# Two message-passing rounds and a filter convolution on one core: eight gather slots from half 48 on, first-round additions two halves later, three sum banks, five one-hot buffers

## The edit

The number of gather slots goes from four to eight for the halves from 48 on; the four new slots lie in the part of the accumulator buffer (`buf_x` in the first round, `buf_a` in the second) that holds the raw rows, and their first use waits for the sums of the raw half that lay there. A fifth one-hot buffer is added; in the first round one-hots are built two halves ahead, in the second three as before. In the first round the sums rotate over three PSUM banks in place of two, and up to half 147 the additions of a half are made two halves later. The first clear of `buf_x` between the rounds waits for the last sums of the first round too. In the last 24 iterations of the first round the chunk is turned behind both halves of the iteration, not between them. `x1_stage` and `dst_bc` are moved out of the new slots, and TensorE's branch for wide windows gets loops over the slots.

```diff
-GATHER_SLOTS = 4
+FIRST_SLOTS, GATHER_SLOTS = 4, 8
+MORE_SLOTS_AT = 48
...
+        fifth_hot = sb("fifth_hot", [P, HALF_TILES, WINDOW])
...
-            spare[:, at:at + half_cols], spare[:, at + half_cols:at + 2 * half_cols])]
+            spare[:, at:at + half_cols], spare[:, at + half_cols:at + 2 * half_cols],
+            *(spare[:, i * half_cols:(i + 1) * half_cols] for i in range(GATHER_SLOTS - FIRST_SLOTS)))]
...
-        hots = [onehot[:, 0], onehot[:, 1]] + spare_hots
+        hots = [onehot[:, 0], onehot[:, 1]] + spare_hots + [fifth_hot[:, :, :]]
...
-        sum_banks = 2 * (ps_b[3], ps_a[0][:, WIDE:2 * WIDE])
+        sum_banks = [(ps_b[3], ps_a[0][:, WIDE:2 * WIDE]), (ps_b[3], ps_a[0][:, WIDE:2 * WIDE], ps_b[0])]
...
-        AHEAD = 3
+        AHEAD = (2, 3)
...
+        def slot_of(half):
+            return half % (GATHER_SLOTS if half >= MORE_SLOTS_AT else FIRST_SLOTS)
+
+        def uses(p, slot, half):
+            return sum(slot_of(k) == slot for k in range(2 * RAW_ITERS[p], half + 1))
...
                 for half in range(2 * RAW_ITERS[p], 2 * ITERS):
-                    h = half % GATHER_SLOTS
-                    if half >= 2 * RAW_ITERS[p] + GATHER_SLOTS:
-                        pool.wait_ge(s_agg[p], half + (1 - 2 * RAW_ITERS[p] - GATHER_SLOTS))
+                    h = slot_of(half)
+                    if h >= FIRST_SLOTS and uses(p, h, half) == 1:
+                        pool.wait_ge(s_raw_agg, RAW_BEFORE[p] // HALF_TILES + h - FIRST_SLOTS + 1)
+                    elif uses(p, h, half) > 1:
+                        last_use = max(k for k in range(half) if slot_of(k) == h)
+                        pool.wait_ge(s_agg[p], last_use + (1 - 2 * RAW_ITERS[p]))
...
                     pool.wait_ge(s_raw_agg, 2 * RAW_ITERS[0])
+                    pool.wait_ge(s_agg[0], 2 * (ITERS - RAW_ITERS[0]))
                     nc.gpsimd.memset(buf_x[:, 0:RAW_TILES * P], 0.0).then_inc(s_clear, 1)
...
+                later = p == 0 and not beyond and k < 2 * CHUNK_ITERS
...
-                for j in range(0 if summed else 1 if closing else 2):
-                    accumulate(p, acc, r, h, j, bases, 2 * u + h)
+                if later and r > RAW_ITERS[p]:
+                    for j in range(2):
+                        accumulate(p, acc, r - 1, h, j, earlier, banks[(k - 2) % len(banks)])
+                if later and k == 2 * CHUNK_ITERS - 1:
+                    for j in range(2):
+                        accumulate(p, acc, r, 0, j, bases, banks[(k - 1) % len(banks)])
+                if not later or k == 2 * CHUNK_ITERS - 1:
+                    for j in range(0 if summed else 1 if closing else 2):
+                        accumulate(p, acc, r, h, j, bases, bank)
...
-                        pe.wait_ge(s_acc[p], r2 * 8 + (4 * u + 2 * h - 4 * RAW_ITERS[p] + 6))
+                        pe.wait_ge(s_acc[p], k * 2 + ((4 if len(banks) == 3 else 6) - 4 * RAW_ITERS[p]))
...
                     for r in range(CHUNK_ITERS, ITERS):
-                        aggregate(0, r // 2, r % 2, 0, False)
+                        for h in range(2):
+                            aggregate_half(0, 2 * r + h, False)
                         pe.wait_ge(s_acc[0], (r - RAW_ITERS[0]) * 4 + SUMS)
                         turn_nodes(TURNED + r - CHUNK_ITERS, r - CHUNK_ITERS, buf_a)
-                        aggregate(0, r // 2, r % 2, 1, False)
```

More of the change, by code:

```diff
@@ L45 @@
 MSG_COLS = 20 * 512
-COLS = TILES + GATHER_SLOTS * HALF_TILES
+COLS = TILES + FIRST_SLOTS * HALF_TILES
 LAST_TILES = -(-E // P) - (TILES - HALF_TILES)
@@ L100 @@
 assert 0 < LAST_TILES <= GROUP_TILES
+assert MORE_SLOTS_AT % GATHER_SLOTS == 0 and GATHER_SLOTS == 2 * FIRST_SLOTS and (2 * ITERS) % FIRST_SLOTS == 0
 assert ITERS % 2 == 0 and all(end % 2 == 0 for end in PART_ENDS) and CHUNK_ITERS % 2 == 0
@@ L222, in gnn_program @@
         place_stage = work[:, SLOTS * TD + 3 * HOT:SLOTS * TD + 3 * HOT + 2 * HALF_TILES].rearrange("p (h t) -> p h t", h=2)
-        x1_stage = buf_a[:, 2 * WIDE:3 * WIDE]
+        x1_stage = buf_a[:, 9 * WIDE:10 * WIDE]
         rows_in = buf_a[:, 2 * WIDE:2 * WIDE + STEP_SLOTS * GROUP_TILES * ROW].rearrange("p (q t n) -> p q t n", q=STEP_SLOTS, t=GROUP_TILES)
@@ L229, in gnn_program @@
                   for i in range(4)]
-        dst_bc = buf_a[:, 0:COLS_HALF].bitcast(i16).rearrange("p (h n) -> p h n", h=2)
+        dst_bc = buf_a[:, 5632 + P:5632 + P + COLS_HALF].bitcast(i16).rearrange("p (h n) -> p h n", h=2)
         h_win = buf_a[:, 7168:7680].rearrange("p (h j n) -> p h j n", h=2, j=2)
@@ L266, in gnn_program @@
         ps_w = [ps_a[1][:, j * WIDE:(j + 1) * WIDE] for j in range(2)]
-        sum_banks = 2 * (ps_b[3], ps_a[0][:, WIDE:2 * WIDE])
-        ps_sums = [[bank[:, j * WINDOW:(j + 1) * WINDOW] for j in range(2)] for bank in sum_banks]
+        sum_banks = [(ps_b[3], ps_a[0][:, WIDE:2 * WIDE]), (ps_b[3], ps_a[0][:, WIDE:2 * WIDE], ps_b[0])]
+        ps_sums = [[[bank[:, j * WINDOW:(j + 1) * WINDOW] for j in range(2)] for bank in two_or_three] for two_or_three in sum_banks]
         lanes = ps_a[2][:, 0:2 * HOT].rearrange("p (j n) -> p j n", j=2)
@@ L353, in rows_out, with gathers @@
             return ((each if stores is None else stores) + (1 + rnd * each)) * 16
[L355 to L361, removed]
+        def slot_of(half):
+            return half % (GATHER_SLOTS if half >= MORE_SLOTS_AT else FIRST_SLOTS)
+        def uses(p, slot, half):
+            return sum(slot_of(k) == slot for k in range(2 * RAW_ITERS[p], half + 1))
+        def gathers(p, slot, j, used, closing):
+            missing = GROUP_TILES - LAST_TILES if j == 0 else GROUP_TILES
+            before = uses(0, slot, 2 * ITERS - 1) * GROUP_TILES - (missing if slot == slot_of(2 * ITERS - 1) else 0)
+            return (used * GROUP_TILES - (missing if closing else 0) + p * before) * 16
         def raw_tile(p, k):
@@ L1069, in step_table, with accumulate @@
                         link(nc.vector.memset(window_at[:, first + STEPS_IN[i]:first + n], FAR))
-            def accumulate(p, acc, r, h, j, bases, slot):
+            def accumulate(p, acc, r, h, j, bases, bank):
                 g = (r - RAW_ITERS[p]) * 4 + (2 * h + j)
@@ L1076, in accumulate @@
                 at = acc[:, ds(bases[2 * h + j], WINDOW)]
-                nc.vector.tensor_tensor(at, at, ps_sums[slot][j], ALU.add).then_inc(s_acc[p], 1)
+                nc.vector.tensor_tensor(at, at, bank[j], ALU.add).then_inc(s_acc[p], 1)
             def beyond_window(p, acc, r, h):
@@ L1228, in raw_beyond, with round_half @@
                         keep_places(half // 2, half % 2, half)
-            def round_half(p, acc, r, u, h, i, bases, beyond):
+            def round_half(p, acc, r, u, h, i, bases, beyond, earlier=None):
                 k = r * 2 + h
+                banks = ps_sums[0 if beyond else 1 - p]
+                bank = banks[h if beyond else k % len(banks)]
+                later = p == 0 and not beyond and k < 2 * CHUNK_ITERS
                 t = None if beyond else raw_tile(p, k - 2)
@@ L1238, in round_half @@
                     ranked = ranked_with(p, k)
-                    if k + AHEAD < 2 * ITERS:
-                        build_onehot(p, k + AHEAD, (2 * u + h + AHEAD) % 4)
+                    if k + AHEAD[p] < 2 * ITERS:
+                        build_onehot(p, k + AHEAD[p], (k + AHEAD[p]) % len(hots))
                     if t is not None:
@@ L1245, in round_half @@
                     if p == 1 and k == 2 * ITERS - 1:
-                        accumulate(p, acc, r, h, 0, bases, 2 * u + h)
+                        accumulate(p, acc, r, h, 0, bases, bank)
                         last_y()
@@ L1267, in round_half @@
                         message_raw(p, t)
-                    if raw_half(p, k - 4) is not None:
-                        accumulate_raw(p, acc, raw_half(p, k - 4), (k + 1 - 2 * RAW_ITERS[p]) * 2)
+                    behind = 2 if later else 0
+                    if raw_half(p, k - 4 - behind) is not None:
+                        accumulate_raw(p, acc, raw_half(p, k - 4 - behind), (k + 1 - behind - 2 * RAW_ITERS[p]) * 2)
                     if p == 1:
@@ L1288, in round_loop, with round_rows @@
                         round_half(p, acc, r, r % 2, h, i, bases, beyond)
+            def round_rows(p, acc, first, end):
+                bases = None
+                for r in range(first, end):
+                    earlier, bases = bases, load_bases(r)
+                    for h in range(2):
+                        round_half(p, acc, r, r % 2, h, None, bases, False, earlier)
             def hots_ahead(p):
-                for half in range(2 * RAW_ITERS[p], 2 * RAW_ITERS[p] + AHEAD):
-                    build_onehot(p, half, half % GATHER_SLOTS)
+                for half in range(2 * RAW_ITERS[p], 2 * RAW_ITERS[p] + AHEAD[p]):
+                    build_onehot(p, half, half % len(hots))
             def count_beyond():
@@ L1304, in count_round @@
                 hots_ahead(0)
```

(62 more changed lines are left out.)

## The program it belongs to

```python
def _round(x, w, b, gamma, beta, src, dst, etype):      # twice, with w1.. and w2..
    h = relu(_bn(x, gamma, beta))
    h = einsum('nd,od->no', h, w) + b                   # (N, 5*128)
    msg = h.reshape(N, 5, 128)[src, etype]              # one row per edge
    return segment_sum(msg, dst, num_segments=N)

x = _layernorm(x + (_round(_round(x, ...), ...) + x))
h = x @ W_in
W_ij = (ssp(f_ij @ Wf1 + bf1) @ Wf2 + bf2) * f_ij_cutoff
out = segment_sum(h[dst] * W_ij, src, num_segments=N)
x = _layernorm(x + ssp(out @ Wo1 + bo1) @ Wo2 + bo2)
```

## Where the time went without the edit

| | value |
|---|---|
| time, median of 3 | 6353.35 us (6352.54 to 6353.49) |
| profiled execution | 6355.58 us, span 6353.7 us |
| mean granted TensorE clock | 0.729 of full speed |
| GpSimd (POOL) busy | 4600.9 us (72%) |
| TensorE (PE) busy | 4104.3 us (65%) |
| VectorE (DVE) busy | 3957.4 us (62%) |
| ScalarE (ACT) busy | 1405.4 us (22%) |

### Profiler output for the unedited kernel

The page is one execution under the profiler, slowest core; times in us unless marked ns, Lnnn a source line. Parts: engine busy times, 40 slices in busy tenths (PEclk is TensorE's granted clock), DMA queues, the critical chain, the costliest instruction groups (busy, mean ns, idle before and its releaser), DMA issues. The chain is left out here.

```text
span 6353.7 us, 77049 instructions
## 1 busy us (share of the span) xinstructions
PE 4104.3 (65%) x22648; PEld 3340.6 (53%) x22648; DVE 3957.4 (62%) x7203; ACT 1405.4 (22%) x3513; POOL 4600.9 (72%) x4789
## 2 busy tenths in 40 slices
PE   7454545444444755454444555677778999899887
PEld 4343334333333444333333444566657888788786
DVE  6665444443333788777666666644446777777688
ACT  4000000000000200000000000455555555555404
POOL 5777777777777777777777777677777777777704
PEclk9666555555555866555555566878779999999999
DMA  9111111111222611111111233333336777677686
GB/s 347 59 53 53 52 53 52 53 52 54 66 66 74 240 53 53 53 52 53 52 53 53 79 92 92 110 109 111 110 111 219 234 227 228 219 235 225 198 289 204
DMA packets 448917, 760.19 MB, mean 120 GB/s; under 512 B 106558, under 2 KB 208512, under 8 KB 447778
## 3 DMA queue, kind: packets, MB, share of 16 engines
q1 hardware_dynamic: 297924, 433.80, 21.9%
q0 software_dynamic: 150592, 321.58, 16.3%
HBM read 542.21 MB, written 212.75 MB: 119 GB/s over the span
## 5 line engine op out<-in xcount | busy, mean ns | idle before, releaser
L604 POOL DMA_INDIRECT edge_rows<-messages,msg_idx x1472 | 1406.5, 955 | 448.5 <-issue 448.5
L1730 PE MATMUL banks<-onehot,edge_rows 128*128 128x128 f32 x2944 | 667.9, 398 | 890.7 <-DMA edge_rows<-messages,msg_idx 890.4
L1730 PEld LDWEIGHTS banks<-onehot,edge_rows 128*128 128x128 f32 x2944 | 573.1, 290 | 1001.3 <-DMA edge_rows<-messages,msg_idx 1001.1
L665 POOL DMA_INDIRECT sorted_rows<-edge_rows,msg_idx x784 | 757.9, 967 | 262.1 <-issue 229.0
L665 POOL DMA_INDIRECT sorted_rows<-buf_a,msg_idx x784 | 757.7, 966 | 239.0 <-issue 233.6
L604 POOL DMA_INDIRECT buf_a<-messages,msg_idx x747 | 711.9, 953 | 234.3 <-issue 227.3
L604 POOL DMA_INDIRECT buf_x<-messages,msg_idx x747 | 716.0, 958 | 227.5 <-issue 227.3
L1850 PE MATMUL banks<-work,buf_a 128*128 128x128 f32 x5640 | 699.5, 280 | 132.1 <-DVE work L1432 89.5
L1850 PEld LDWEIGHTS banks<-work,buf_a 128*128 128x128 f32 x5640 | 662.4, 194 | 159.2 <-issue 121.2
L1077 DVE TENSOR_TENSOR buf_a<-buf_a,banks 128x128 f32 x371 | 107.0, 288 | 998.7 <-PE banks L1730 961.1
L1730 PE MATMUL banks<-x_onehot,buf_x 128*128 128x128 f32 x1494 | 361.0, 418 | 509.1 <-DMA buf_x<-messages,msg_idx 473.6
(11 more groups left out here) (212 smaller groups left out, 7123.4 us busy)
## 6 DMA issues: line engine op xcount, KB each, us to landing
buf_a<-sorted_rows SPq DMA_DIRECT2D x705, 288.0 KB
messages<-work SPq DMA_DIRECT2D x196, 320.0 KB, 3.5
buf_a<-dst_rows SPq DMA_DIRECT2D x198, 256.0 KB
buf_a<-in_attr SPq DMA_DIRECT2D x198, 128.0 KB
buf_a<-h_in SPq DMA_DIRECT2D x396, 64.0 KB
edge_rows<-messages,msg_idx POOLq DMA_INDIRECT x1472, 2.5
sorted_rows<-edge_rows,msg_idx POOLq DMA_INDIRECT x784
sorted_rows<-buf_a,msg_idx POOLq DMA_INDIRECT x784
```

The lines of the kernel that those rows point to most:

```text
L604: nc.gpsimd.indirect_dma_start(gathered[p][h][:, t, :], None, source, bass.IndirectOffsetOnAxis(ap=msg_idx[:, half * HALF_TILES + t:half * ...
L665: nc.gpsimd.indirect_dma_start(sorted_rows, bass.IndirectOffsetOnAxis(ap=places[:, column:column + 1], axis=0), msg_halves[2 * u + h][:, t ...
L1730: last = nc.tensor.matmul(ps_sums[slot][j], rows_in_group[:, t, :], hot[:, j * GROUP_TILES + t, :], start=(t == 0), stop=(t == tiles - 1))
```

## On the chip

The kernel needs nearly the same time, 0.16% more.

| | before | after |
|---|---|---|
| time, median | 6353.48 us (6350.13 to 6359.62) | 6362.92 us (6360.32 to 6368.73) |
| ratio, after to before | | 1.0016, 95% interval 1.0011 to 1.0021 |
| span of the profiled execution | 6353.7 us | 6361.4 us |
| POOL busy | 4600.9 us | 4607.5 us |
| mean granted TensorE clock | 0.729 | 0.720 |

The changed kernel is slower by 9.4 us, less than 0.2% but clear of the noise, where 1 us was forecast and 6359 us was the upper bound.

A forecast was written before the change was run, and what follows sets the result against it. The prediction took GpSimd's issue of indirect gathers to bound both rounds, with only the handover on the path: 6353.35 + 0 + 1.0 = 6354.3 us, between 6350 and 6359, with a chance of 0.92 for within 0.2%.

The forecast's parts named there:

- GpSimd's issue bounds both rounds and no gather waits for a slot: Both gather rounds: bound by GpSimd's issue of indirect gathers, idle time all "issue", 0.305 us each; no removed waits, 0 us.
- more slots, buffers and banks gain nothing: Both rounds: eight slots, fifth one-hot buffer, third bank and later additions only give slack to engines behind GpSimd; 0 us.
- 1486 gathers: First round: its gathers were said to fill 170.8 to about 2043 us at close to 1.26 us each.
- the term of 0 us for the rounds: Both gather rounds: no gather is removed and none gets longer or shorter, so the change there is 0 us.
- neither duration nor gap depends on the slot: Gathers on GpSimd: 952 ns each and 0.305 us between them were taken to stay as they are; 0 us.
- The row that the prediction rested on: Profile row of the gathers before the change: 952 ns in the middle, 903.2 us of issue idle over 2964 gathers.
- The clear's wait for the last sums: Handover between rounds: the clear waits until 2046.85, ends near 2055.9, before the first raw gather at 2056.96; delay of 4 us covered.
- The turn behind both halves: End of first round: turn of four blocks, 1.06 us, pushes the counts, the copy awaiting them and the second transform; 1.0 us.
- The rest of the span: Behind the gathers: the end of the second round and the convolution keep their order, 0 us.
- The strongest way to a slower kernel: VectorE late from one-hots two halves ahead and six additions at half 147, GpSimd waits for slots; about 6368 us, chance 0.05.
- The rival: The slower case: VectorE late, GpSimd waiting for slots, the clear's 4 us showing too; about 6368 us, chance 0.05.
- the sentence that a faster kernel would need shorter gathers: Gathers: a faster kernel needs fewer or shorter ones, and the diff has none; chance 0.03 for faster by over 0.2%.

## Review

### Why the prediction was wrong

The measured outcome is 9.4 us slower, and the main cause is that GpSimd's gathers of the first round got longer: 108 of 1483 took over 1.00 us after the change and 63 before, because VectorE's lane counts, additions with both inputs in SBUF, now begin more often in the last 0.2 us ahead of a gather. By the traces this makes 7.0 us; another 1.6 us lie between the rounds (point 4). With the counts in PSUM the kernel before lost all these long gathers but one and took 6343.88 us against 6354.08; with the counts 0.44 us later the changed kernel fell from 108 long gathers to 20 and took 6353.0 us against 6354.08.

1. That GpSimd's issue bounds both rounds and no gather waits for a slot was right, and stays right: all idle time between gathers is "issue" before and after. From it came rightly that more slots, buffers and banks gain nothing. With the slots alone put back to four the kernel still took 6366.06 us against 6355.95 before; with VectorE's order and the turn put back, and all the rest kept, it took 6354.77 against 6354.08. (The 1486 gathers that the prediction gives the first round are 1483, half of 2966.)

2. The step that failed is the term of 0 us for the rounds, in the words "neither duration nor gap depends on the slot". True of the slot, but the duration depends on what VectorE does as the gather starts, and the change reorders just that. The row that the prediction rested on had the sign of it: a gather's duration was 947 ns at the least, 952 in the middle and 1842 at the most, and the 952 was taken for all. The first round's gathers start from 170.8 to 2042.2 us, 1871.4 us; 1482 steps of 0.952 + 0.305 us make 1862.4, so 9 us in that row were not accounted for. They were lengthened gathers, which could grow or shrink: with the counts in PSUM the first round took 1862.0 us. In the three traces with the new order the first round took 1876.9, 1879.3 and 1878.5 us from the first gather to the last, in the three with the order of before 1871.4, 1871.2 and 1871.2: 7.0 us in the mean. The long gathers' time over 0.952 us accounts for it: 15.3, 18.0 and 16.6 us against 9.8, 9.9 and 9.8, which is 6.8 us in the mean.

   Why the new order is worse in this kernel is a matter of phase. A gather starts every 1.26 us. Before, each half of VectorE's work started from its additions, which waited for the sums of that half; now the additions are made late, the first half of an iteration starts from a wait for TensorE's raw transform and the second follows without one, so the counts, in pairs 1.15 us apart, sit elsewhere against the gathers. That the new place is worse and not better is how it fell out, and a copy of 0.5 us ahead of the counts turned it round.

3. The clear's wait for the last sums was forecast as covered, and was: the clear ran from 2051.27 to 2059.90, and the first raw gather (of node rows, for the second round) began at 2063.76, released by ScalarE 3.85 us after it. In the kernel with order and turn put back that wait is still there, and its first raw gather began 14.7 us behind the last gather of the first round, as in the kernel before. (Two small slips: from 2043.20 to 2046.85 are 3.65 us, not 4, and the end forecast for the clear is then 2055.5, not 2055.9.)

4. The turn behind both halves was given 1.0 us, by way of TensorE's counts and VectorE's copies. The sign was right, the way was another and the size too small. TensorE's last count ended at 2054.09 in the changed kernel, and the copy that reads the counts began only at 2056.46, behind the batch norm. What is late is ScalarE: its copy of the last chunk waits 2.39 us for the store of the chunk ahead, and the square root of the batch norm stands behind that copy, 2.15 us later than its input. From the last gather of the first round to the first raw gather, the four traces with the turn behind took 17.2, 17.2, 16.6 and 17.2 us, the four with the turn between 14.7, 15.2, 15.1 and 14.7: 2.1 us in the mean, and no overlap. Up to the first message gather of the second round, the whole handover, they took 126.0, 125.5, 124.3 and 125.5 us against 124.1, 124.1, 124.1 and 122.7: 1.6 us in the mean. The stretch between, which no edit touches, varies by 1.7 us from trace to trace. Single times can't show so little.

5. Together 7.0 + 1.6 = 8.6 us of the 9.4. The second round's 1.3 us in the first pair of traces is lengthened gathers too: 18 long ones after the change and 12 before, beside other VectorE instructions. But over eight traces that round took 1864.2 to 1867.6 us with no pattern by the edits, so this part is not shown to come from the change. The rest of the span, 2323 us behind the last gather, did not move, as forecast.

6. The strongest way to a slower kernel was named as VectorE being late, so that GpSimd waits for slots. It didn't happen: the idle time between gathers stayed "issue" throughout. The rival missed that two engines can hinder each other without a semaphore between them. And the sentence that a faster kernel would need shorter gathers, of which the diff has none, stood close to the point: the same kernel has shorter gathers to gain, 10 us of them, and the diff loses some.

### What to carry to other kernels

Where one engine's back-to-back instructions set the time, look at their minimum, mean and maximum and not at the middle alone. A mean above the middle asks which of them are long and what ran beside them; here it was a neighbour, and reordering that neighbour moved it though no wait changed. Next to GpSimd DMA issues, let a frequent VectorE addition read one of its inputs from PSUM: in the kernel before that gained 10 us for the same counts, more than the whole change cost. And when work on one engine is put behind a critical step, follow it through the stores and copies that it feeds: they may share an in-order engine with the next critical instruction.

### What the runs showed of the hardware

- A VectorE addition of 392 bf16 columns with both inputs in SBUF (0.35 us) that begins 0.04 to 0.2 us ahead of an indirect gather on GpSimd lengthens the gather, from 0.95 us to 1.12 when it begins 0.05 us ahead and to 1.01 when it begins 0.17 us ahead: the gather ends 0.82 to 0.84 us behind the addition's end. One that begins with the gather is lengthened itself, to 0.39 us; one that begins 0.1 us or more behind the gather's start leaves both alone, so the clash lies in the first part of the gather. The same page of the Trainium skill ("SBUF — State Buffer"), section "SBUF: two separate sides", says that whichever of the two starts first holds the shared pair of ports for its whole instruction and the other blocks; here the gather's end hangs on the addition's end, which agrees.
- Additions are not the only ones. In the second round a float32 copy from SBUF to SBUF (0.41 us) began 0.035 to 0.12 us ahead of a gather 9 times before the change and 10 times after, and all 19 gathers took 1.12 to 1.21 us; before the change, for one:

```profile
3578.53 0.41 DVE L1143 COPY buf_x<-zero_col 128x512 f32<-128x512 f32 x1
```

```profile
3578.58 1.19 POOL L604 DMA_INDIRECT buf_a<-messages,msg_idx  x1 [0.30 <-issue]
```

- With one input in PSUM the addition takes 0.56 us in place of 0.35, and no gather was lengthened by 81 of them in the same place.
- Eight gather slots in place of four changed neither the gap of 0.305 us between gathers nor their 952 ns.
